# One ring of row buffers in the last stage, and three shared chunks in the list stage, in a transformer block on one core

## The chip, the cores and the metric

The kernel runs on 1 core of one Trainium2 chip. The metric is the device time of one execution in microseconds (us). The core has five engines with queues of their own: PE (TensorE, matmuls), DVE (VectorE), ACT (ScalarE), POOL (GpSimd) and SP (SyncE, which issues transfers). ACT and POOL issue transfers too.

## The reference, cut to what matters

One post-norm block over x of shape (2, 2048, 512), 4096 tokens in all:

```python
x = layernorm(x + attention(x))        # 32 heads of 16, 8 key heads, rotary
scores = sqrt(softplus(x @ gate_w.T))  # 8 experts, the 2 best by scores + gate_b
y = sum over the 2 picked e:  (cw * silu(x @ w1[e].T) * (x @ w3[e].T)) @ w2[e].T
z = (silu(x @ sw1.T) * (x @ sw3.T)) @ sw2.T      # the shared expert, every token
out = layernorm(x + y + z)
```

Inner width of an expert is 352.

## The kernel before, in words

The program is a row of stages, each a block at whose end all engines meet: `project`, `attend`, `mix` (output projection, first norm, router), `last_lists`, `routed_experts`, `finish_tokens`. The change touches the last three.

The shared expert works on chunks of 512 tokens, eight of them, in the order `sh.order` (chunks 6 and 7 first, whose halves are still in SBUF; then 0 to 5). Below, "chunk j" is the j-th of that order. Each chunk is three *products* V = 3j, 3j+1, 3j+2 (inner columns 128, 128, 96). For one V: PE runs `gate_up` (16 matmuls, L1194, on the chunk's `halves`), ACT `silu` (L1216), DVE `product` (L1231), ACT `split_high` (L1223), DVE `split_low` (L1237), and PE `down` (8 matmuls, L1207), which adds into `ps_y`. PE's order is gate_up(V), then down(V-2). So gate_up(V) needs product V-2, and down(V-2) needs split_low V-2, which DVE runs right after product V-1. The first `down` of a chunk also needs `ps_y` free: DVE must have run `finish` of the chunk before (four adds, L1739 or L1337).

`last_lists` (L1264) runs chunks 0 and 1 on PE, ACT and DVE, while POOL writes the token lists and gathers rows for the first six tiles. DVE adds x1 (loaded by SP into `sh.x1`), and SP stores the sum into `total0` (L1287). `routed_experts` (L1355) runs 72 tiles of 128 rows; POOL adds each result into `total0` or `total1` with an indirect transfer (L1418) and at the stage's end waits until all have landed (L1438).

`finish_tokens` (L1616) runs chunks 2 to 7 (products 6 to 23) and the last norm of all eight. The sum of a chunk is `total0` + `total1` + shared result: SP loads `total0` rows (1 MB, L1662, L1664, L1671), POOL issues a transfer that adds `total1` rows onto them in SBUF (L1678, L1682; "accumulate" below). Chunks 0 and 1 go into `res`, both counted on the one semaphore `res_added`; the others into a ring of four `x1` buffers, and `finish` adds `ps_y` to a ring buffer and writes to one of two `res` buffers. Then per chunk: `measure` on DVE (bn_stats L1748, bn_aggr L1752), `root` on ACT (Sqrt, L1700, with a table load before it and one before the next silu), `scale` on DVE (L1756, L1759), and a 1 MB store by ACT (L1705; the last chunk in four pieces, L1710). Which V a step follows is written by hand: chunks 0 and 1 are measured at V = 7 and 8, chunk j from 2 on is finished at 3j+4, measured at 3j+5 and scaled at 3j+6. Within one V, DVE runs product(V), split_low(V-1), then finish, scale, measure. `measure` of chunks 0 and 1 begins with this wait, and `finish` with these:

```python
dve.wait_ge(res_added, EARLY * 16)                          # measure, j < EARLY
dve.wait_ge(sh.down_done, (j + 1) * sh.UN)                  # finish
dve.wait_ge(total_added[m % RING], (m // RING + 1) * 16)
dve.wait_ge(stored[j % 2], j // 2 * 16)
```

SP's order in this stage: six loads at once, then for each later chunk a wait for `up_ready`, a load of halves (two buffers, taken in turn), and, from chunk 6 on, a wait for `y_read` and a load of `total0` rows.

Of the kernel before, what the change touches and what calls it, by code (L numbers as in the profile page):

```python
# [26 lines left out]
P = 128  # L27
# [654 lines left out]


# [468 lines left out]
class Shared:  # L1152
# [6 lines left out]
    def __init__(self, nc, ctx, sem, keep, B, T):  # L1159
# [3 lines left out]
        self.nc, self.w13, self.w2, self.halves = nc, keep["w13"], keep["w2"], keep["halves"]  # L1163
        self.order = [*LATE, *(c for c in range(B * T // CH) if c not in LATE)]
        self.x1 = [sb(f"x1n{i}", [P, SUB, C], F32) for i in range(2)]
        self.halves_loaded = [sem(f"s_halves_loaded{i}") for i in range(2)]
# [16 lines left out]

    def gate_up(self, pe, V):
        j, m = V // self.UN, V % self.UN
        i0, ni = MI[m]
        if m == 0 and j >= len(LATE):
            pe.wait_ge(self.halves_loaded[j % 2], (j - len(LATE)) // 2 * 16 + 16)
        if V >= 2:
            pe.wait_ge(self.hid_ready, V - 1)  # L1190
        for which, ps, ready in ((0, self.ps_g, self.gate_ready), (1, self.ps_u, self.up_ready)):
            for k in range(KC):
                for h in range(2):
                    last = self.nc.tensor.matmul(ps[V % 2][0:ni, :], self.w13[:, which, k, E * INTER + i0:E * INTER + i0 + ni],  # L1194
                                                 self.halves[j % 2][:, h, k, :], start=(k == 0 and h == 0),
                                                 stop=(k == KC - 1 and h == 1))
            last.then_inc(ready, 1)
# [66 lines left out]
def last_lists(nc, sem, d, keep, sh, B, T):  # L1264
# [3 lines left out]
    LAST = len(LATE) * sh.UN  # L1268
    rt, picks, logits = keep["route"], keep["picks"], keep["logits"]
    with ExitStack() as ctx:  # L1270
# [6 lines left out]
        def _(sp):  # L1277
            for j in range(2):
                sp.dma_start(sh.x1[j][:, :, :], rows(d["x1"], sh.order[j])).then_inc(sh.x1_loaded[j], 16)
            for stored in keep["halves_stored"]:  # L1280
                sp.wait_ge(stored, (NT // SUB - len(LATE)) // 2 * 16)
            for j in range(2):
                sp.wait_ge(sh.up_ready, (j + 1) * sh.UN)
                sp.dma_start(sh.halves[j][:, :, :, :], d["x1_halves"][sh.order[j + 2]]).then_inc(sh.halves_loaded[j], 16)
            for j in range(2):
                sp.wait_ge(sh.y_read, (j + 1) * SUB)
                sp.dma_start(rows(d["total0"], sh.order[j]), sh.x1[j][:, :, :]).then_inc(base_stored, 16)  # L1287
# [44 lines left out]
        def _(dve):  # L1332
            def finish(j):
                dve.wait_ge(sh.down_done, (j + 1) * sh.UN)
                dve.wait_ge(sh.x1_loaded[j], 16)
                for s in range(SUB):
                    nc.vector.tensor_tensor(sh.x1[j][:, s, :], sh.ps_y[s][:, :], sh.x1[j][:, s, :], ALU.add)\  # L1337
# [8 lines left out]
            for V in range(2, LAST):  # L1346
                sh.product(dve, V)
                sh.split_low(dve, V - 1)
                if V == sh.UN + 1:
                    finish(0)  # L1350
            sh.split_low(dve, LAST - 1)
            finish(1)


def routed_experts(nc, sem, d, keep, sh):  # L1355
# [8 lines left out]
    with ExitStack() as ctx:  # L1364
# [24 lines left out]
        y_added = [sem(f"y_added{i}") for i in range(2)]  # L1389
# [16 lines left out]
        def _(pool):  # L1406
            def add_rows(n, r):

                par = r % 2
                if isinstance(n, int) and n == 0 and r < 2:  # L1410
                    if par == 0:
                        pool.wait_ge(keep["base_stored"], 32)
# [24 lines left out]
            for i in range(2):  # L1437
                pool.wait_ge(y_added[i], NTILE // 2 * 16)  # L1438
# [175 lines left out]
def finish_tokens(nc, sem, d, keep, sh, B, T, out):  # L1614
# [3 lines left out]
    EARLY = len(LATE)  # L1618
    FIRST, END = EARLY * sh.UN, NCHUNK * sh.UN
    with ExitStack() as ctx:  # L1620
# [5 lines left out]
        res = [sb(f"res{i}", [P, SUB, C]) for i in range(2)]  # L1626
        x1 = [*sh.x1, *(sb(f"x1n{i}", [P, SUB, C]) for i in range(2))]
        RING = len(x1)
# [3 lines left out]
        x1_loaded = [*sh.x1_loaded, *(sem(f"fin_x1_loaded{i}") for i in range(2))]  # L1632
        total_added = [sem(f"fin_total_added{i}") for i in range(RING)]
        res_loaded, res_added = sem("fin_res_loaded"), sem("fin_res_added")
# [3 lines left out]
        stored = [sem(f"fin_stored{i}") for i in range(2)]  # L1638
        block = ctx.enter_context(nc.Block())


        def due(V, first_at, early_at):
            found = []
            for j in range(NCHUNK):
                at = FIRST + early_at + j if j < EARLY else sh.UN * j + first_at
                if at == V:
                    found.append(j)
            return found

        def to_finish(V):  # L1650
            return [j for j in range(EARLY, NCHUNK) if sh.UN * j + 4 == V]

        def to_measure(V):
            return due(V, 5, 1)

        def to_scale(V):
            return due(V, 6, 2)

        @block.sync
        def _(sp):  # L1660
            for j in range(EARLY):
                sp.dma_start(res[j][:, :, :], rows(d["total0"], sh.order[j])).then_inc(res_loaded, 16)  # L1662
            for m in range(RING):
                sp.dma_start(x1[m][:, :, :], rows(d["total0"], sh.order[EARLY + m])).then_inc(x1_loaded[m], 16)  # L1664
            for j in range(EARLY + 2, NCHUNK):
                sp.wait_ge(sh.up_ready, (j - 1) * sh.UN)
                sp.dma_start(sh.halves[j % 2][:, :, :, :], d["x1_halves"][sh.order[j]]).then_inc(sh.halves_loaded[j % 2], 16)
                m = j - EARLY
                if m >= RING:
                    sp.wait_ge(sh.y_read, (j - RING + 1) * SUB)  # L1670
                    sp.dma_start(x1[m % RING][:, :, :], rows(d["total0"], sh.order[j])).then_inc(x1_loaded[m % RING], 16)  # L1671

        @block.gpsimd
        def _(pool):

            pool.wait_ge(res_loaded, EARLY * 16)
            for j in range(EARLY):
                pool.dma_start(res[j][:, :, :], rows(d["total1"], sh.order[j]), accum_op=ALU.add).then_inc(res_added, 16)  # L1678
            for m in range(NCHUNK - EARLY):

                pool.wait_ge(x1_loaded[m % RING], (m // RING + 1 + (1 if m % RING < EARLY else 0)) * 16)
# [177 lines left out]
```

## Time and profile before

| what | value |
|---|---|
| time, median of 3 runs | 3647.26 us (3644.06 to 3651.76) |
| the profiled execution's own time | 3644.04 us |
| its span, first to last instruction | 3642.2 us |
| PE busy | 3448.3 us (95%) |
| DVE, ACT, POOL busy | 3029.2 us (83%), 2576.5 us (71%), 523.0 us (14%) |
| mean granted TensorE clock | 0.969 |
| `last_lists`, first instruction to that of the next stage | 3098.9 to 3148.1 us |
| `routed_experts` | 3148.1 to 3497.05 us |
| `finish_tokens` | 3497.05 to 3642.2 us, 145.15 us |

The page's first part gives busy time by engine over the whole span, of which attention takes most; the three stages that the change touches are the last 15% of it. They are read from the time-ordered views: the timeline of each engine, the waits in a stretch, and the landing times of transfers by source line. Times there are us from the span's start.

### The profile page before, as it was taken

What the parts mean: (1) busy time and instruction counts of PE and PEld (TensorE: products, weight loads), DVE (VectorE), ACT (ScalarE), POOL (GpSimd) and SP (SyncE); (2) the same over time, 40 slices, a digit from 0 to 9 for tenths busy, and PEclk for the clock granted to TensorE, in tenths of its full rate; (3) what the DMA queues carried; (4) which work ended last, traced back from release to release, by engine and by line L of the source; (5) the groups of instructions that cost most, each with busy time, mean ns of one, the idle gap of its engine ahead of it and who ended that gap; (6) DMA issues with size and microseconds to landing.
All of it is one profiled execution on the core that took longest, in us unless ns stands there. A gap on an engine that the chain in (4) does not pass through costs nothing. (4 is left out here: it accounts for less than half of the span.)

```text
span 3642.2 us, 72626 instructions
## 1 busy us (share of the span) xinstructions
PE 3448.3 (95%) x28702; PEld 1532.2 (42%) x28703; DVE 3029.2 (83%) x3331; ACT 2576.5 (71%) x4774; POOL 523.0 (14%) x607
## 2 busy tenths in 40 slices
PE   8949999999999999999999999999999898799968
PEld 5623333333333333333333333333333355577734
DVE  4558999999999999999999999999999356455526
ACT  2206888888888888888888888888888745233322
POOL 3340111001001000100010010001001013455520
PEclk9967999999999999999999999999999998899988
DMA  4562111102101010201111020102101165466685
GB/s 134 150 188 79 37 37 30 23 14 57 27 15 46 25 29 14 57 14 26 34 39 23 15 62 13 23 15 62 23 14 46 47 237 191 119 116 113 114 187 164
DMA packets 123829, 242.07 MB, mean 66 GB/s; under 512 B 29696, under 2 KB 33184, under 8 KB 120448
## 3 DMA queue, kind: packets, MB, share of 16 engines
q1 hardware_dynamic: 71808, 116.89, 11.8%
q0 software_dynamic: 37360, 89.41, 10.5%
q10 hardware_dynamic: 14352, 31.46, 2.4%
q8 instruction: 217, 3.56, 0.4%
q14 instruction: 92, 0.75, 0.1%
HBM read 136.13 MB, written 100.47 MB: 65 GB/s over the span
## 5 line engine op out<-in xcount | busy, mean ns | idle before, releaser
L638 DVE TENSOR_REDUCE blockmax<-ps_m 128x2 f32<-128x1024 f32 x2048 | 2494.1, 1225 | 105.7 <-PE ps_m L532 84.7
L625 ACT ACTIVATE probs<-ps_s 128x512 f32<-128x512 f32 x4096 | 2222.7, 596 | 426.6 <-PE ps_s L564 398.0
L532 PE MATMUL ps_m<-kT,qT 48*128 48x512 f32 x4096 | 1493.7, 458 | 52.3 <-DMA qT<-scratch_q_parts 34.1
L564 PE MATMUL ps_s<-qT,kT 50*128 50x512 f32 x4096 | 1524.6, 450 | 18.3 <-ACT probs L625 18.3
L578 PE MATMUL ps_o<-probs,vs 128*32 128x256 f32 x16384 | 1299.3, 392 | 0.0
L564 PEld LDWEIGHTS ps_s<-qT,kT 50*128 50x128 f32 x4096 | 624.0, 186 | 863.3 <-ACT probs L625 801.3
L578 PEld LDWEIGHTS ps_o<-probs,vs 128*32 128x32 f32 x16384 | 330.6, 108 | 735.7 <-ACT probs L625 362.4
L532 PEld LDWEIGHTS ps_m<-kT,qT 48*128 48x128 f32 x4096 | 598.1, 188 | 92.7 <-DVE blockmax L638 55.7
L421 POOL COPY vs<-v_all 128x256 f32<-128x256 f32 x64 | 25.5, 399 | 2207.5 <-PE ps_o L578 2195.3
L1022 PE MATMUL ps_w<-wo,attnT 128*128 128x512 f32 x256 | 125.3, 637 | 13.3 <-DMA gate<-in_gate_wT 13.3
L1418 POOL DMA_INDIRECT scratch_total<-moe_y,moe_entry x72 | 114.2, 1586 | 145.7 <-ACT moe_y L1526 71.2
L158 PE MATMUL ps_q<-wqkv,xt 128*128 128x512 f32 x256 | 117.5, 603 | 12.9 <-DMA xt<-in_xT 12.9
L187 ACT ACTIVATE qk<-ps_q 128x512 f32<-128x512 f32 x32 | 19.1, 597 | 148.5 <-PE ps_kv L158 148.5
L1569 DVE TENSOR_TENSOR moe_xl<-ps_mx,moe_xh 128x512 f16<-128x512 f32 x72 | 49.8, 692 | 76.8 <-ACT moe_xh L1532 76.8
L1480 PE MATMUL ps_my<-w,moe_high 128*128 (+1 forms) x216 | 93.9, 435 | 3.4 <-issue 1.9
L1544 ACT CAST moe_high<-ps_mh 128x384 fp32r<-128x384 f32 x72 | 34.2, 474 | 83.9 <-PE ps_mh L1467 83.9
L251 DVE TENSOR_TENSOR prod<-qk,rope 128x320 f32<-128x320 f32 x32 | 15.8, 492 | 93.3 <-ACT v_all L189 93.3
L1457 PE MATMUL ps_mg<-w,moe_xh 128*128 x288 | 87.7, 315 | 1.6 <-DVE moe_xl L1569 1.6
L1457 PE MATMUL ps_mg<-w,moe_xl 128*128 x288 | 87.7, 315 | 0.0
L1457 PE MATMUL ps_mu<-w,moe_xh 128*128 x288 | 87.2, 313 | 0.0
L1457 PE MATMUL ps_mu<-w,moe_xl 128*128 x288 | 87.0, 313 | 0.0
L1480 PE MATMUL ps_my<-w,moe_low 128*128 (+1 forms) x216 | 85.6, 396 | 0.0
(206 smaller groups left out, 2215.9 us busy)
## 6 DMA issues: line engine op xcount, KB each, us to landing
qT<-scratch_q_parts SPq DMA_DIRECT2D x384, 64.0 KB, 2.2
scratch_q_parts<-stage SPq DMA_DIRECT2D x32, 512.0 KB, 6.2
kT<-scratch_k_parts SPq DMA_DIRECT2D x96, 128.0 KB, 4.7
scratch_total<-zero POOLq DMA_DIRECT2D x36, 256.0 KB, 8.6
xt<-in_xT SPq DMA_DIRECT2D x8, 1024.0 KB, 5.4
scratch_attnT<-result SPq DMA_DIRECT2D x256, 32.0 KB
attnT<-scratch_attnT SPq DMA_DIRECT2D x8, 1024.0 KB, 8.4
x<-in_x SPq DMA_DIRECT2D x32, 256.0 KB, 3.5
```

Source lines behind the costliest of these rows:

```text
L158: last = nc.tensor.matmul(ps[u % 2][:, 0:w], xt[i][:, k, s * P:(s + 1) * P], wqkv[:, k, at:at + w], start=(k == 0), stop=(k == KC - 1))
L532: last = nc.tensor.matmul(ps[:, side, :], qT[r][rows, u * P:(u + 1) * P], kT[kr][rows, kb * CH:(kb + 1) * CH], start=True, stop=True)
L564: nc.tensor.matmul(ps_s[q % RING][:, :], kT[r // NCH % 2][rows, s * P:(s + 1) * P], qT[r % NQ][rows, x // 2 * CH:(x // 2 + 1) * CH], start ...
L578: last = nc.tensor.matmul(ps_o[32 * j:32 * j + 32, h * CH // 2:(h + 1) * CH // 2], vs[par][:, s, :], probs[s % NR][:, j * CH + h * CH // 2 ...
L625: nc.scalar.activation(probs[s % NR][:, j * CH:(j + 1) * CH], ps_s[q % RING][:, :], ACT.Exp).then_inc(probs_ready, 1)
L638: nc.vector.reduce_max(blockmax[rr % 2][:, :, u, kb], ps[:, :, :], AX.X).then_inc(max_scores_read, 1)
L1022: last = nc.tensor.matmul(ps_w[front % NW][:, :], attnT[i][:, k, s * P:(s + 1) * P], wo[:, k, :], start=(k == 0), stop=(k == KC - 1))
L1418: pool.indirect_dma_start(out=d[f"total{par}"], out_offset=at, in_=y[r % YR][:, :], in_offset=None, compute_op=ALU.add).then_inc(y_added[p ...
L1457: last = nc.tensor.matmul(ps[r % 2][:, 0:INTER], part[r % 2][:, c * P:(c + 1) * P], w13[:, which, c, bass.ds(e * INTER, INTER)], start=(c ...
L1480: last = nc.tensor.matmul(ps_y[:, :], part[r % 2][0:ni, m * P:(m + 1) * P], w, start=(m == 0 and part is high), stop=(m == PARTS - 1 and p ...
L1544: nc.scalar.copy(high[r % 2][:, :], ps_h[:, 0:PARTS * P]).then_inc(high_ready, 1)
L1569: nc.vector.tensor_tensor(xl[r % 2][:, :], ps_x[r % 2][:, :], xh[r % 2][:, :], ALU.subtract).then_inc(x_split, 1)
```

## The change

Three shared chunks instead of two run in `last_lists` (products 0 to 8). There are four halves buffers: SP loads the halves of chunks 2 and 3 at that stage's start, of chunks 4 to 6 as buffers come free, and of chunk 7 in `finish_tokens`. x1 rows for the third chunk are loaded into the first x1 buffer once its store has landed. `routed_experts` waits for three base stores before its first addition; the wait at its end for all additions moves from POOL to SP's start of `finish_tokens`.

`finish_tokens` then runs products 9 to 23 and has one ring of four row buffers (*slots*). The table `COMES` gives the order p = 0 to 7 in which chunks pass through it, 0, 3, 1, 4, 2, 5, 6, 7, with the V at which each is measured; finish is one V earlier, scale one V later. SP loads `total0` into slot p % 4, POOL adds `total1`, DVE adds `ps_y` in place (chunks 3 to 7), measures and scales in place, and ACT stores from it. Loads and stores of a slot count on one semaphore, so the load of p waits for the store of p-4.

```diff
@@ last_lists, SP
+            for j in (0, 1):
+                sp.dma_start(x1[j][:, :, :], rows(d["x1"], sh.order[j])).then_inc(sh.x1_loaded[j], 16)
+            sh.load_halves(sp, d, 2)
+            sh.load_halves(sp, d, 3)
+            for j in range(BESIDE_CHUNKS):
                 sp.wait_ge(sh.up_ready, (j + 1) * sh.UN)
-                sp.dma_start(sh.halves[j][:, :, :, :], d["x1_halves"][sh.order[j + 2]]).then_inc(sh.halves_loaded[j], 16)
-            for j in range(2):
+                sh.load_halves(sp, d, j + HALVES)
                 sp.wait_ge(sh.y_read, (j + 1) * SUB)
-                sp.dma_start(rows(d["total0"], sh.order[j]), sh.x1[j][:, :, :]).then_inc(base_stored, 16)
+                sp.dma_start(rows(d["total0"], sh.order[j]), x1[j % 2][:, :, :]).then_inc(base_stored, 16)
+                if j + 2 < BESIDE_CHUNKS:
+                    sp.wait_ge(base_stored, (j + 1) * 16)
+                    sp.dma_start(x1[j % 2][:, :, :], rows(d["x1"], sh.order[j + 2])).then_inc(sh.x1_loaded[j % 2], 16)
...
@@ routed_experts, POOL
-            for i in range(2):
-                pool.wait_ge(y_added[i], NTILE // 2 * 16)
...
@@ finish_tokens
+    COMES = ((0, FIRST + 2), (3, 3 * sh.UN + 5), (1, 3 * sh.UN + 6), (4, 4 * sh.UN + 5), (2, 4 * sh.UN + 6),
+             (5, 5 * sh.UN + 5), (6, 6 * sh.UN + 5), (7, 7 * sh.UN + 5))
+    RING = 4
...
+            for i in range(2):
+                sp.wait_ge(keep["y_added"][i], keep["n_tiles"] // 2 * 16)
+            for p, (j, _) in enumerate(COMES):
+                if p >= RING:
+                    sp.wait_ge(moved[p % RING], p // RING * MOVES)
+                sp.dma_start(rows_of[p % RING][:, :, :], rows(d["total0"], sh.order[j])).then_inc(moved[p % RING], 16)
+                if p == 3:
+                    sp.wait_ge(sh.up_ready, (EARLY + 1) * sh.UN)
+                    sh.load_halves(sp, d, EARLY + 4)
...
+            for p, (j, _) in enumerate(COMES):
+                pool.wait_ge(moved[p % RING], p // RING * MOVES + 16)
+                pool.dma_start(rows_of[p % RING][:, :, :], rows(d["total1"], sh.order[j]), accum_op=ALU.add)\
+                    .then_inc(added[p % RING], 16)
```

How SP's transfers stand, from the list stage on (`base_rows` are the x1 buffers, `halves` and `shared_halves` the four halves buffers). Before, in `last_lists`:

```order
L1279 DMA shared_x1n0<-scratch_x1 128x4x512
L1279 DMA shared_x1n1<-scratch_x1 128x4x512
L1284 DMA halves0<-scratch_x1_halves 128x4096
L1284 DMA halves1<-scratch_x1_halves 128x4096
L1287 DMA scratch_total0<-shared_x1n0 128x4x512
L1287 DMA scratch_total0<-shared_x1n1 128x4x512
```

Now, in `last_lists`, SP's queue in the changed kernel:

```order
L1290 DMA base_rows0<-scratch_x1 128x4x512
L1290 DMA base_rows1<-scratch_x1 128x4x512
L1190 DMA shared_halves2<-scratch_x1_halves 128x4096
L1190 DMA shared_halves3<-scratch_x1_halves 128x4096
L1190 DMA halves0<-scratch_x1_halves 128x4096
L1297 DMA scratch_total0<-base_rows0 128x4x512
L1300 DMA base_rows0<-scratch_x1 128x4x512
L1190 DMA halves1<-scratch_x1_halves 128x4096
L1297 DMA scratch_total0<-base_rows1 128x4x512
L1190 DMA shared_halves2<-scratch_x1_halves 128x4096
L1297 DMA scratch_total0<-base_rows0 128x4x512
```

There are five more transfers, and SP's last one, the third base store, follows the third chunk's adds.

DVE in the middle of `finish_tokens`, from the product after one `finish` up to the next `finish` (`fin_res` is the result buffer, L1748 measure, L1759 scale, L1739 finish). Before, for every chunk from 2 on:

```order
L1231 TENSOR_TENSOR fin_hid<-fin_u,fin_gated 96x512
L1237 TENSOR_TENSOR fin_low<-fin_hid,fin_high 128x512
L1748 BN_STATS fin_stats<-fin_res 128x6 x4
L1752 BN_AGGR fin_meanvar<-fin_stats 128x2 x4
L1231 TENSOR_TENSOR fin_hid<-fin_u,fin_gated 128x512
L1237 TENSOR_TENSOR fin_low<-fin_hid,fin_high 96x512
L1756 RECIPROCAL fin_rstd<-fin_std 128x4
L1759 TENSOR_SCALAR fin_res<-fin_res,fin_meanvar,fin_rstd 128x512 x4
L1231 TENSOR_TENSOR fin_hid<-fin_u,fin_gated 128x512
L1237 TENSOR_TENSOR fin_low<-fin_hid,fin_high 128x512
L1739 TENSOR_TENSOR fin_res<-fin_y,shared_x1n 128x512 x4
```

Now, on DVE between the finish of chunk 3 and that of chunk 4 (`fin_rows` is a slot, L1742 measure, L1753 scale, L1733 finish):

```order
L1240 TENSOR_TENSOR fin_hid<-fin_u,fin_gated 96x512
L1246 TENSOR_TENSOR fin_low<-fin_hid,fin_high 128x512
L1742 BN_STATS fin_stats<-fin_rows 128x6 x4
L1746 BN_AGGR fin_meanvar<-fin_stats 128x2 x4
L1240 TENSOR_TENSOR fin_hid<-fin_u,fin_gated 128x512
L1246 TENSOR_TENSOR fin_low<-fin_hid,fin_high 96x512
L1750 RECIPROCAL fin_rstd<-fin_std 128x4
L1753 TENSOR_SCALAR fin_rows<-fin_rows,fin_meanvar,fin_rstd 128x512 x4
L1742 BN_STATS fin_stats<-fin_rows 128x6 x4
L1746 BN_AGGR fin_meanvar<-fin_stats 128x2 x4
L1240 TENSOR_TENSOR fin_hid<-fin_u,fin_gated 128x512
L1246 TENSOR_TENSOR fin_low<-fin_hid,fin_high 128x512
```

A second measure (of p = 2, chunk 1) now stands between two products; its scale follows chunk 4's finish. The same holds between the finishes of chunks 4 and 5, with p = 4 (chunk 2).

## Rows read from the trace of the kernel before

**Rows 1.** Waits from 3480 to 3645 us: total, times, longest.

```profile
PE fin_y L1207 <- DVE fin_low L1237: 23.9, 3, 20.9
DVE fin_stats L1748 <- DMA fin_res<-scratch_total: 21.9, 1, 21.9
...
PE fin_y L1207 <- DVE fin_res L1739: 5.7, 1, 5.7
```

**Rows 2.** Timeline, end of routed_experts and start of finish_tokens: start us, us, what.

```profile
3487.28 1.55 POOL L1418 DMA_INDIRECT scratch_total<-moe_y,moe_entry  x1 [2.01 <-DVE moe_y L1565]
...
3497.05 0.91 SPq L1662 DMA_DIRECT2D fin_res<-scratch_total  x2
...
3503.54 0.69 DVE L1231 TENSOR_TENSOR fin_hid<-fin_u,fin_gated 128x512 f32<-128x512 f32 x1 [6.34 <-PE fin_u L1194]
...
3505.72 2.74 POOL L1678 DMA_DIRECT2D fin_res<-scratch_total  x2 [16.89 <-DMA fin_res<-scratch_total]
...
3530.19 2.48 DVE L1748 BATCH_NORM_STATS2 fin_stats<-fin_res 128x6 f32<-128x512 f32 x4 [21.91 <-DMA fin_res<-scratch_total]
...
3535.83 0.68 DVE L1237 TENSOR_TENSOR fin_low<-fin_hid,fin_high 128x512 fp32r<-128x512 f32 x1
```

**Rows 3.** Landing times by line: L1662, L1671 (loads), L1705 (stores), L1678, L1682 (accumulates).

```profile
DMA to landing us min/median/max: 5.6/6.8/8.0
...
DMA to landing us min/median/max: 7.5/8.5/9.5
...
DMA to landing us min/median/max: 4.2/4.8/13.4
...
DMA to landing us min/median/max: 14.6/19.1/23.6
...
DMA to landing us min/median/max: 10.8/26.8/29.0
```

**Rows 4.** Stretches: PE, PEld, DVE, ACT, POOL busy; then PEclk, DMA share, GB/s.

```profile
3549.00:3553.00 4.00, 1.41 (x7) 0.57 (x5) 0.00 (x0) 2.10 (x3) 0.00 (x0) 1.00 1.07 332
3553.00:3557.00 4.00, 0.88 (x2) 0.82 (x3) 3.51 (x6) 0.00 (x0) 0.00 (x0) 0.59 0.95 388
```

**Rows 5.** The chain that ended last, finish_tokens, three `down` of PE: start us, us.

```profile
3556.12 3.75 PE fin_y L1207 x8
...
3601.05 1.87 PE fin_y L1207 x8
...
3606.38 1.87 PE fin_y L1207 x8
```

**Rows 6.** DVE's timeline, one steady chunk of finish_tokens, and its last product.

```profile
3602.96 2.48 DVE L1739 TENSOR_TENSOR fin_res<-fin_y,fin_x1n 128x512 f32<-128x512 f32 x4 [0.52 <-PE fin_y L1207]
...
3607.68 2.46 DVE L1748 BATCH_NORM_STATS2 fin_stats<-fin_res 128x6 f32<-128x512 f32 x4
...
3612.70 0.69 DVE L1231 TENSOR_TENSOR fin_hid<-fin_u,fin_gated 128x512 f32<-128x512 f32 x1 [2.28 <-ACT fin_gated L1216]
...
3614.11 1.92 DVE L1759 TENSOR_SCALAR fin_res<-fin_res,fin_meanvar,fin_rstd 128x512 f32<-128x512 f32 x4
...
3622.48 0.69 DVE L1231 TENSOR_TENSOR fin_hid<-fin_u,fin_gated 96x512 f32<-96x512 f32 x1 [1.03 <-issue]
```

**Rows 7.** Timeline: last_lists ends and routed_experts begins; then attend ends, mix begins.

```profile
3135.84 2.48 DVE L1337 TENSOR_TENSOR shared_x1n<-early_y,shared_x1n 128x512 f32<-128x512 f32 x4 [3.48 <-PE early_y L1207]
3138.35 0.37 SPq L1287 DMA_DIRECT2D scratch_total<-shared_x1n  x1
...
3142.78 0.97 POOL L1260 DMA_INDIRECT moe_x<-scratch_x,moe_entry  x1 [0.75 <-POOL moe_entry L1251]
3148.10 1.09 PE L1451 MATMUL ps_mx<-identf,moe_x 128*128 128x128 f32 x4 [12.30 <-PEq L1270]
...
2900.91 0.28 SPq L384 DMA_DIRECT2D scratch_sums<-result  x1
2902.58 0.20 POOL L732 MEMSET route_ones<- 128x128 f32 x1 [76.44 <-POOLq L305]
```

More of the change, by code:

```diff
@@ L1653, in to_measure @@
         def to_measure(V):
-            return due(V, 5, 1)
+            return [(p, j) for p, (j, at) in enumerate(COMES) if at == V]
         def to_scale(V):
-            return due(V, 6, 2)
+            return [(p, j) for p, (j, at) in enumerate(COMES) if at + 1 == V]
         @block.sync
         def _(sp):
[L1661 to L1664, printed above, removed]
@@ L1696, in _, with root @@
             act.wait_ge(eps_set, 1)
-            def root(j):
-                act.wait_ge(var_ready, (j + 1) * SUB)
-                nc.scalar.activation(std[j % 2][:, :, 0], meanvar[j % 2][:, :, 1], ACT.Sqrt, bias=eps[:, :]).then_inc(std_ready, 1)
-            def store(j):
-                if j < NCHUNK - 1:
-                    act.wait_ge(out_ready, (j + 1) * SUB)
-                    act.dma_start(rows(out, sh.order[j]), res[j % 2][:, :, :]).then_inc(stored[j % 2], 16)
+            def root(p):
+                act.wait_ge(var_ready, (p + 1) * SUB)
+                nc.scalar.activation(std[p % 2][:, :, 0], meanvar[p % 2][:, :, 1], ACT.Sqrt, bias=eps[:, :]).then_inc(std_ready, 1)
@@ L1706, in store @@
+            def store(p, j):
+                if p < NCHUNK - 1:
+                    act.wait_ge(out_ready, (p + 1) * SUB)
+                    act.dma_start(rows(out, sh.order[j]), rows_of[p % RING][:, :, :]).then_inc(moved[p % RING], 16)
                     return
                 for s in range(SUB):
-                    act.wait_ge(out_ready, j * SUB + s + 1)
+                    act.wait_ge(out_ready, p * SUB + s + 1)
                     at = sh.order[j] * CH + s * P
-                    act.dma_start(out[at:at + P, :], res[j % 2][:, s, :]).then_inc(stored[j % 2], 16)
@@ L1726, in _ @@
-            act.wait_ge(stored[0], NCHUNK // 2 * 16)
-            act.wait_ge(stored[1], (NCHUNK // 2 + SUB - 1) * 16)
+                    act.dma_start(out[at:at + P, :], rows_of[p % RING][:, s, :]).then_inc(moved[p % RING], 16)
+            for V in range(FIRST, END + 5):
+                if V < END:
+                    sh.silu(act, V)
+                if FIRST < V <= END:
+                    sh.split_high(act, V - 1)
+                for p, j in to_measure(V):
+                    root(p)
+                for p, j in to_scale(V - 1):
+                    store(p, j)
@@ L1772, in _, with scale @@
[L1772 to L1779 removed]
+                    nc.vector.bn_aggr(meanvar[p % 2][:, s, :], stats[p % 2][:, s, :]).then_inc(var_ready, 1)
+            def scale(p):
+                dve.wait_ge(std_ready, p + 1)
+                nc.vector.reciprocal(rstd[p % 2][:, :, :], std[p % 2][:, :, :]).then_inc(rstd_ready, 1)
+                dve.wait_ge(rstd_ready, p + 1)
+                for s in range(SUB):
+                    nc.vector.tensor_scalar(rows_of[p % RING][:, s, :], rows_of[p % RING][:, s, :], meanvar[p % 2][:, s, 0:1],
+                                            rstd[p % 2][:, s, 0:1], ALU.subtract, ALU.mult).then_inc(out_ready, 1)
@@ L1782, in n_tiles @@
+            for V in range(FIRST, END + 5):
+                if V < END:
+                    sh.product(dve, V)
+                if FIRST < V <= END:
+                    sh.split_low(dve, V - 1)
+                for p, j in to_finish(V):
+                    finish(p, j)
+                for p, j in to_scale(V):
+                    scale(p)
+                for p, j in to_measure(V):
+                    measure(p, j)
 def n_tiles(tokens):
```

129 lines of the change are left out of this document (36 added, 93 removed).

## The prediction

> **What bounds the kernel now.** I read the table of times, then the waits of the last two stages, then the timelines around the longest of them. Times below with "s" are counted from 3497.05, where `finish_tokens` begins [rows 2].
>
> The waits show that the last stage is not held by work. DVE waits 21.9 us, once, for the two accumulates of chunks 0 and 1 to land, and PE waits 20.9 us for the split_low behind that measure, then 5.7 us for the first `finish` [rows 1]. The steady part is PE's: two `down` that follow each other start 3601.05 and 3606.38, 5.33 us apart, so a product costs 5.33 us, 1.87 for its `down` and 3.46 for its gate_up [rows 5]. The first product stands at s = 6.5 [rows 2]. Eighteen products without a stall would put the last one at 6.5 + 2 x 3.46 + 15 x 5.33 = 93.4; it stands at 3622.48, s = 125.4 [rows 6]. So 32 us of the stage's 145.15 are stalls and their after-effects. From the last product to the end of the span are 3642.2 - 3622.48 = 19.7 us.
>
> In the list stage PE has nothing to do for 12.3 us before the next stage [rows 7]: POOL's lists and gathers end last, at 3143.75, and the next stage begins 4.35 us behind them. At the end of the attention, where SP's last transfer is the last thing that happens (2901.19), the next stage begins 1.39 us behind it [rows 7]. Two prices, then, for a stage's end: 4.35 behind POOL, 1.39 behind SP.
>
> **The change, part by part.** Durations come from the profiled execution, whose own time of 3644.04 is the base. It lies 3.2 below the median of the three runs, at their low end.
>
> *Third chunk in the list stage.* Three products x 5.33 = 16.0 us more on PE. DVE's last adds end 3138.32 before [rows 7], so 3154.3 now, and SP's third base store, behind them, is issued by 3154.7. With SP last the next stage begins 1.39 later, 3156.1: **+8.0**. With 4.35 it would be +11.0, and it can't be under +6.6. I take 1.39 since the engine that ends last is then the same. POOL has 11 us until it would end last again, which covers the two new 1 MB loads of halves at the start (5.6 to 8.0 us a load [rows 3]). SP's wait for the first base store holds back only the reload of x1 and the halves of chunks 5 and 6: store at 3129, at most 13.4 to land, load 9.5 [rows 3], so 3152, which is when the third adds begin. That is tight at those prices, and some 9 us early at the lower ones. The first addition in `routed_experts` comes many us into that stage, so its wait for a third store costs nothing.
>
> *Wait for the additions, from POOL to SP.* POOL's last addition is issued 3487.28 and ends 3488.83; the stage begins 8.2 us later [rows 2], as POOL waits for the landing. Without that wait, POOL's end plus 4.35 gives 3493.2: **-3.9**. If POOL's end of stage holds until the landing anyway it is 0, and at 1.39 it is -6.8. SP's loads now wait for the landing instead. By the same 4.35 that was 3492.7, so they don't start later than PE.
>
> *Last stage, 15 products for 18.* Without stalls the last product is at 6.5 + 2 x 3.46 + 12 x 5.33 = 77.4 and the end at 97.1. What stalls stay:
>
> The first wait is for slot 0 alone. Its load lands 5.6 after issue [rows 3], POOL issues at 5.9, and the accumulate lands 14.6 later, which is the smaller of L1678's two, the first in POOL's queue beside running loads, as this one is: 20.5. From such a landing to the end of the next split_low went 3530.19 to 3536.51, 6.3 us [rows 2], so down(11) can start at 26.8. PE, with product 11 done at 13.4, is ready for it at 13.4 + 2 x 5.33 = 24.1. Stall **2.7** (0 if the accumulate takes 10.8, 11.7 if 23.6).
>
> From there DVE is crowded: six products carry four measures where they carried two. A measure and the silu behind it (root and two table loads on ACT) hold DVE 3607.68 to 3612.70, 5.0; a product with its split_low takes 1.2, with reciprocal and scale 3.3, and finish 2.5 [rows 6]. Scale of p0, product, finish(3): 32.5, **0.4** behind PE. Then 1.2, measure p1 5.0, 3.3, measure p2 5.0, 1.2, finish(4) 2.5: 50.7. PE, from 32.5, is ready for down(15) after three products, 48.5. Stall **2.2**. Then scale 2.1, 1.2, 5.0, 3.3, 5.0, 1.2, finish(5) 2.5: 71.0, while PE is ready for down(18) at 66.7. That alone is 4.3.
>
> But finish(5) also needs slot 1 a second time: store, load, accumulate in a row. ACT can issue the store of p1 only behind the root of p2, at 45. The store lands in 4.2 alone, in 13.4 beside an accumulate [rows 3]; the accumulate of p4 runs then. I take 9.5, the price of a 1 MB load in such company (L1671), so 54.5; the load at the lower 7.5, 62.0; POOL's accumulate in 10.8, 73.1 with its reaction. Finish ends at 75.6, a stall of 8.9. After a wait of 5.7 us the granted clock was 0.59 of full, 1.2 GHz for part of the stretch [rows 4], and the next `down` took 3.75 for 1.87 [rows 5]: 1.9 more, **10.8** in all. Between 4.3 (transfers in time) and 20.5 (13.4, 9.5, 14.6).
>
> Slot 2 turns in time: its store goes out behind the root of p3, at 57, and 9.5, 7.5 and 10.8 later p6 is there, 85. PE, from down(18) at 75.6, is ready for down(21) three products later, 91.6, so finish(6) must begin by 89. Slot 3 has a chunk's time more. Stage: 97.1 + 2.7 + 0.4 + 2.2 + 10.8 = 113.2 for 145.15, **-32.0**.
>
> Sum: 3644.04 + 8.0 - 3.9 - 32.0 = **3616.1**.
>
> **The rivals.**
>
> *Transfers in time.* The store of p1 lands in its 4.2 and the rest as above or sooner, so that DVE's crowding, 4.3, is all of the third stall and the clock stays up: -6.5, **3609.6**. For it: four of seven stores took 4.8 or less, as the median says [rows 3]. Against it: p4's accumulate is issued just ahead of that store.
>
> *Three queues at once.* While p5's accumulate runs, SP loads p6 and ACT stores p2 and p3. An accumulate took 10.8 at best and 14.6 beside one busy queue, 3.8 more; beside two, 18.4, that is +7.6, **3623.7**. The Trainium skill, DMA: Bandwidth & Descriptors, section Queues, rings and completion order, speaks against this change in that way: a DMA engine goes round the queues that have work, packet by packet, so a third busy queue takes a third of it. By equal turns the store beside one accumulate should at most double, yet it went from 4.2 to 13.4 [rows 3]; the trace bears out the sharing, not the equal parts.
>
> *The ends of stages don't give.* Both cost 4.35 and POOL's end holds to the landing: +11.0 and 0, together 6.9 more, **3623.0**.
>
> *Slower: PE stays at the lower clock.* The stalls at products 11, 12, 15 and 18 come 16 us apart; before there were two, then none. If the clock falls at the first and doesn't come back until after the third, products 11 to 20 cost twice 5.33 as the one `down` of 3.75 for 1.87 did [rows 5]: +53, **3669**. It decides from the seventh such product on: 27.9 of gain plus the 7.3 us that 0.2% is make 35.2, or 6.6 x 5.33. Against it: 2.7 and 2.2 are short beside the 5.7 that showed a fall [rows 1, 4], and the chain has 1.87 again after it [rows 5].
>
> **How the numbers follow.** The forecast has 0.45, transfers in time 0.25, three queues 0.18, the ends of stages 0.07, slower 0.03. The last 0.02 is for the upper prices all at once (+11.0, 0, first stall 11.7, third 20.5: about 3642), no change that could be told: a measurement here can tell about 0.2%, 7.3 us. So faster 0.95, same 0.02, slower 0.03. The lower bounds together (+6.6, -6.8, stalls 0, 2.2, 4.3) give 3602; 3603 to 3631 takes in all but the slow case and the sum of the upper prices.
>
> **What would show it.** Right: the next stage some 8 us later than 3148.1; `finish_tokens` some 113 us long; the wait for the first accumulate a few us; one PE wait of about 9 us before a `down` that waits for finish(5), with DVE waiting for `fin_added1`. Wrong: no such wait (in time), a wait near 17 us with p5's accumulate over 18 (three queues), a granted clock near 0.5 through the middle of the stage (slower), or the list stage ending behind POOL or behind the reload of x1.

## The result, and the profile after

The changed kernel takes 3615.19 us (median of 4 runs, 3612.70 to 3622.99) beside 3647.66 (median of 4) for the kernel before: a ratio of 0.9917, 95% interval 0.9901 to 0.9933. The profiled execution took 3612.70, its span is 3610.9. Most of the gain is in the last stage, as the forecast of 3616.1 had it; the terms inside that stage came out differently.

The ends of the two earlier stages, in the timeline of the changed kernel:

```profile
3095.72 0.93 SPq L1290 DMA_DIRECT2D base_rows<-scratch_x  x2
...
3149.08 2.48 DVE L1350 TENSOR_TENSOR base_rows<-early_y,base_rows 128x512 f32<-128x512 f32 x4 [3.48 <-PE early_y L1216]
3151.59 0.36 SPq L1297 DMA_DIRECT2D scratch_total<-base_rows  x1
3152.40 1.08 PE L1462 MATMUL ps_mx<-identf,moe_x 128*128 128x128 f32 x4 [3.36 <-PEq L1279]
...
3491.82 1.55 POOL L1431 DMA_INDIRECT scratch_total<-moe_y,moe_entry  x1 [2.01 <-DVE moe_y L1576]
3498.47 2.66 SPq L1671 DMA_DIRECT2D fin_rows<-scratch_total  x4
```

The list stage, from SP's first load of x1 rows to the next stage's first matmul, is 56.7 us long; before it was 3148.10 - 3098.89 = 49.2. That is +7.5, and PE's idle time at its end is 3.36 where it was 12.30 [rows 7]. The next stage begins 0.45 behind the end of SP's last issue (3151.95). From POOL's last addition to the last stage's first load are 6.65 us, before 9.77 [rows 2]: -3.1. The last stage takes 3610.9 - 3498.47 = 112.4 for 145.15: -32.7. Together -28.3. The profiled executions differ by 31.3; the other 3 lie ahead of the change's first stage, which began 3.2 earlier here. That is a difference between executions: in the runs below this stage begins anywhere from 3090.2 to 3111.0 us. So stages are compared below, and ratios only for the whole.

The waits of the changed kernel, 3485 to 3612 us (total, times, longest):

```profile
DVE fin_hid L1240 <- ACT fin_gated L1225: 11.5, 5, 2.4
...
DVE fin_stats L1742 <- DMA fin_rows<-scratch_total: 7.1, 1, 7.1
PE fin_y L1216 <- DVE fin_rows L1733: 7.0, 2, 4.6
...
PE fin_y L1216 <- DVE fin_low L1246: 6.1, 2, 4.2
...
DVE fin_rows L1733 <- DMA fin_rows<-scratch_total: 0.5, 1, 0.5
```

They answer to [rows 1]. DVE's wait for the first landing has gone from 21.9 to 7.1, PE's wait behind it from 20.9 to 4.2. In place of one wait of 5.7 for a finish there are two, 2.4 and 4.6. The first row is not new: five times DVE waits some 2.3 us for a silu that ACT runs late, behind a root and a table load, and before it did so as often and as long:

```profile
DVE fin_hid L1231 <- ACT fin_gated L1216: 11.4, 5, 2.3
```

The last row decides on the third stall: when DVE came to chunk 5's finish, the rows were missing for only 0.5 us. Its turn of slot 1 (store, load, accumulate), and DVE and PE behind it, in the timeline:

```profile
3546.06 0.38 ACTq L1705 DMA_DIRECT2D out<-fin_rows  x1
3554.27 9.46 SPq L1671 DMA_DIRECT2D fin_rows<-scratch_total  x2
3560.38 1.28 POOL L1682 DMA_DIRECT2D fin_rows<-scratch_total  x1 [13.82 <-DMA fin_rows<-scratch_total]
3570.17 2.48 DVE L1733 TENSOR_TENSOR fin_rows<-fin_y,fin_rows 128x512 f32<-128x512 f32 x4 [0.51 <-DMA fin_rows<-scratch_total]
...
3572.80 0.76 PE L1216 MATMUL fin_y<-w,fin_high 128*128 128x512 f32 x1 [4.63 <-DVE fin_rows L1733]
```

Store 8.2, load 6.1 to POOL's issue, accumulate 9.8 to DVE's start: 24.1. What a wait of over 4 us does to the clock, in stretches (columns as in [rows 4]):

```profile
3522.47:3526.47 4.00, 0.15 (x1) 0.15 (x2) 1.69 (x8) 3.68 (x6) 0.00 (x0) 1.00 1.13 207
3526.47:3530.47 4.00, 4.00 (x12) 2.60 (x13) 4.00 (x8) 0.00 (x0) 0.00 (x0) 0.60 1.13 206
...
3570.47:3574.47 4.00, 1.67 (x4) 1.42 (x5) 3.96 (x9) 0.67 (x1) 0.50 (x1) 0.65 0.95 365
3574.47:3578.47 4.00, 4.00 (x10) 1.84 (x10) 4.00 (x11) 0.00 (x0) 1.01 (x1) 0.50 0.53 83
```

PE stood still for most of the first stretch and for the first 2.3 us of the third. Behind the wait of 4.2 the granted clock was still 1.00 when PE began again at 3526.32, and 0.50, which is 1.2 GHz, from 3527.32 to 3530.32. In the wait of 4.6 it fell while PE still stood: it was 0.50 from 3571.80 to 3572.75. The `down` behind the wait of 4.2 took 2.99 and the next gate matmuls 2.67 for 1.89: 1.9 lost. Behind 4.6 they took 3.75 and 2.96: 2.9 lost. Behind the wait of 2.4 nothing was lost.

### The profile page after: what moved, and what is told of

Same layout as the page of the kernel before. It is cut to its first block and busy times, and to the rows that moved or that the text cites. A ratio compares the mean times of both kernels' runs of the same rounds, so it can differ in the third digit from the quotient of the medians.

```text
span 3610.9 us, 72628 instructions
## 1 busy us (share of the span) xinstructions
PE 3444.5 (95%) x28702; PEld 1527.1 (42%) x28703; DVE 3028.4 (84%) x3331; ACT 2578.2 (71%) x4774; POOL 523.1 (14%) x607
## 5 line engine op out<-in xcount | busy, mean ns | idle before, releaser
L1431 POOL DMA_INDIRECT scratch_total<-moe_y,moe_entry x72 | 114.2, 1586 | 154.2 <-ACT moe_y L1537 84.7
L1468 PE MATMUL ps_mg<-w,moe_xh 128*128 x288 | 87.7, 315 | 1.6 <-DVE moe_xl L1580 1.6
L1468 PE MATMUL ps_mg<-w,moe_xl 128*128 x288 | 87.7, 315 | 0.0
```

Of the source, the lines that this page charges most:

```text
L1431: pool.indirect_dma_start(out=d[f"total{par}"], out_offset=at, in_=y[r % YR][:, :], in_offset=None, compute_op=ALU.add).then_inc(y_added[p ...
L1468: last = nc.tensor.matmul(ps[r % 2][:, 0:INTER], part[r % 2][:, c * P:(c + 1) * P], w13[:, which, c, bass.ds(e * INTER, INTER)], start=(c ...
```

## The experiments

Stage lengths are from the profiled execution: last stage from its first load to the span's end. "s" counts from that load. Ratios are to the kernel before on the same chip.

| kernel | last stage | ratio, 95% |
|---|---|---|
| before / changed | 145.15 / 112.4 | 0.9917 (0.9901 to 0.9933) |
| wait back on POOL | 116.1 | 0.9942 (0.9923 to 0.9961) |
| two chunks beside the lists | 122.9 | 0.9945 (0.9930 to 0.9961) |
| before, own semaphores | 134.9 | 0.9975 (0.9960 to 0.9989) |
| first measure later | 110.05 | 0.9920 (0.9904 to 0.9937) |
| eight buffers | 111.55 | 0.9914 (0.9899 to 0.9930) |
| first measure later, eight buffers | 112.1 | 0.9931 (0.9914 to 0.9949) |
| roots on POOL | 114.2 | 0.9946 (0.9930 to 0.9961) |
| all together | 127.0 | 0.9957 (0.9944 to 0.9971) |
| chunk 2 behind chunk 5 | 111.4 | 0.9915 (0.9901 to 0.9929) |
| the same, roots on POOL | 108.7 | 0.9921 (0.9906 to 0.9936) |
| the same, eight buffers, paced | 108.85 | 0.9921 (0.9906 to 0.9936) |
| later loads held | 119.4 | 0.9934 (0.9915 to 0.9952) |

### The parts undone

**The wait back on POOL.**

```diff
@@ routed_experts, POOL
             for r in range(U - BEHIND, U):
                 add_rows(BODIES - 1, r)
+            for i in range(2):
+                pool.wait_ge(y_added[i], NTILE // 2 * 16)
...
@@ finish_tokens, SP
-            for i in range(2):
-                sp.wait_ge(keep["y_added"][i], keep["n_tiles"] // 2 * 16)
```

> The change, with the wait for the two kinds of additions back behind POOL's last addition in routed_experts. Theory (POOL's wait for the landing was on the path, and its move is worth what the traces show: 9.77 us from the last addition's issue to the last stage before, 6.65 after): the gap is 9.8 again, the last stage itself stays 112.4 long, the time rises by 3.1, 3618.3. Rival (the gap is only run-to-run, or POOL's end of stage holds to the landing anyway): gap 6.7, time 3615.2.

```profile
3507.48 1.55 POOL L1431 DMA_INDIRECT scratch_total<-moe_y,moe_entry  x1 [2.01 <-DVE moe_y L1578]
...
3517.03 1.46 SPq L1671 DMA_DIRECT2D fin_rows<-scratch_total  x3
...
3592.32 1.89 DVE L1733 TENSOR_TENSOR fin_rows<-fin_y,fin_rows 128x512 f32<-128x512 f32 x3 [3.97 <-DMA fin_rows<-scratch_total]
```

In this timeline the gap is 9.55, so the move is worth 2.9 to 3.1. The last stage was not 112.4 but 116.1, though from its first load on no instruction was edited: the same turn of slot 1 took 27.6 (store of p1 issued at s = 47.7, chunk 5's finish at 75.3), and DVE waited 4.0 for it. How long the three transfers take differed here by 3.5, where the wait at the third stall is 4.6. By the ratios, 0.9942 and 0.9917, this kernel is some 9 us behind the changed one; their intervals overlap.

**Two chunks beside the lists.**

```diff
-BESIDE_CHUNKS = 3
+BESIDE_CHUNKS = 2
...
+    COMES = ((0, FIRST + 2), (2, 2 * sh.UN + 5), (1, 2 * sh.UN + 6), (3, 3 * sh.UN + 5), (4, 4 * sh.UN + 5),
+             (5, 5 * sh.UN + 5), (6, 6 * sh.UN + 5), (7, 7 * sh.UN + 5))
...
```

> The change, with two chunks beside the lists and not three; ring, order of products and the wait stay. Both theories: the list stage is 7.5 shorter and the last stage has three products more, 16.0. Theory (the stalls in the middle come from the third chunk's measure, which crowds DVE, and not from the ring): the waits of PE before the third and fourth finish fall from 2.4 and 4.6 to 2.4 at most in all, and the slow matmuls behind them go too, some 7.5; last stage about 121, time 3615 to 3617. Rival (the ring's order makes them, two chunks or three): the same stalls, last stage 128, time 3623.7.

The list stage took 49.4 and the last one 122.9; the run's median was 3616.47. One of the two places where two measures stand between two finishes is left, with waits of PE of 3.5 and 2.4 at most, and the theory has it. So the third chunk takes 10.5 from the last stage, not 16, and costs 7.3 in the list stage: by these two executions it is worth 3. By the ratios, 0.9945 and 0.9917 on different chips, it would be some 10, with intervals that just overlap, so its worth is known no better than that.

**Before, with a semaphore for each first accumulate** (the loads count on two semaphores that stand at 2 and 1 by then).

```diff
-            pool.wait_ge(res_loaded, EARLY * 16)
             for j in range(EARLY):
+                pool.wait_ge(res_loaded[j], 16 + 2 - j)
...
-                    dve.wait_ge(res_added, EARLY * 16)
+                    dve.wait_ge(res_added[j], 16)
```

> The kernel before, with a semaphore of its own for each of the two first accumulates, so that the measure of chunk 0 waits for the first alone. Theory (the order is what cost: chunk 1's accumulate lies ahead of all others and its measure follows one product later): DVE's wait of 21.9 splits into about 13 and 5, the second measure still ends at s = 36, and the last stage is 2 to 5 shorter, 140 to 143. Rival (the shared semaphore was the loss): PE's wait of 20.9 falls to 12, and the stage is 9 shorter, 136. Third: nothing, 145.

```profile
3529.27 2.47 DVE L1749 BATCH_NORM_STATS2 fin_stats<-fin_res 128x6 f32<-128x512 f32 x4 [10.67 <-DMA fin_res<-scratch_total]
...
3537.79 2.46 DVE L1749 BATCH_NORM_STATS2 fin_stats<-fin_res 128x6 f32<-128x512 f32 x4
...
3554.77 1.88 DVE L1740 TENSOR_TENSOR fin_res<-fin_y,shared_x1n 128x512 f32<-128x512 f32 x3 [7.20 <-DMA out<-fin_res]
```

The theory fell: the stage is 10.2 shorter, as the rival had it. The first measure begins at s = 20.6 and the second at 29.1 without a wait, so the second accumulate had landed by then, earlier than the theory held. (Part of it is that POOL's first accumulate no longer waits for chunk 1's load; it was issued at s = 6.0 and not 8.7.) A wait of 7.2 follows, for the store out of chunk 0's `res` buffer, into which the first finish writes. The kernel before has the same wait, of 5.5; the ring's finish adds in place and has none:

```profile
3553.49 2.48 DVE L1739 TENSOR_TENSOR fin_res<-fin_y,shared_x1n 128x512 f32<-128x512 f32 x4 [5.48 <-DMA out<-fin_res]
```

With this the gain of 32.7 splits into steps, each from one execution: own semaphores 10.2, ring and order 12.0 (134.9 to 122.9), third chunk 10.5. Inside the second step the ring, the order and the adding in place were not taken apart.

### The row on DVE

**The first measure one product later.**

```diff
-    COMES = ((0, FIRST + 2), (3, 3 * sh.UN + 5), (1, 3 * sh.UN + 6), (4, 4 * sh.UN + 5), (2, 4 * sh.UN + 6),
+    COMES = ((0, FIRST + 3), (3, 3 * sh.UN + 5), (1, 3 * sh.UN + 6), (4, 4 * sh.UN + 5), (2, 4 * sh.UN + 6),
```

> The change, with the first measure one product later (behind product 12 and not 11). Theory (from the landing at s = 21.5 on, DVE's row of measures, scales and finishes sets the end, so PE's wait of 4.2 before its down of product 11 is given back in the middle anyway): that wait goes, the later waits of 2.4 and 4.6 grow by about as much together, the last stage is 111 to 112.5, time 3614 to 3615. Rival (the first stall costs by itself, with the slow matmuls behind it): 4.2 and 1.9 less, last stage 106.3, time 3609.

Between the two: 110.05. PE's wait of 4.2 was gone, but a wait of 4.1 came at chunk 4's finish, with the granted clock down to 0.50 behind it, which had been 2.4 without a loss. The stall was moved and half given back.

**Eight row buffers.**

```diff
-    RING = 4
+    RING = 8
...
+        rows_of = [*(sb(f"rows{i}", [P, SUB, C]) for i in range(4)),
+                   *(keep["w13"][:, which, :, at:at + 2 * C].bitcast(F32) for which in range(2) for at in (0, 2 * C))]
...
-                if p >= RING:
-                    sp.wait_ge(moved[p % RING], p // RING * MOVES)
+                if p >= 4:
+                    sp.wait_ge(loaded[p % 4], 16)
```

> The change, with eight row buffers, four of them laid over weights of the routed experts that the last stage no longer needs, so that no load waits for a store. The fourth finish of the stage (chunk 5) begins at s = 71.7 in the changed kernel, 0.5 after DVE came free; with the wait put back it began at 75.3, 4.0 after. Theory (DVE's row sets it and the ring's three transfers end at about the same time, a little later in some executions): DVE doesn't wait for it any more, it begins at 71.2, and the last stage is 111.5 to 112, 0.5 less than in the changed kernel. Rival (the ring sets it): it begins at 62 to 65 and the stage falls to 105. Other rival (eight accumulates in a row take longer, and the early ones with them): first landing after s = 21.5 by 2 or more, stage 114.

DVE did not wait for chunk 5's rows, its finish began at s = 71.1, the stage took 111.55, as expected. In the changed kernel's profiled execution the ring is worth the 0.5 that DVE waited for it; the two stages differ by 0.9.

**Both edits.**

> The first measure one product later and eight row buffers. Theory (the two are apart: the first gave 2.4 of the stage, the second takes away the 1.6 that DVE waited for chunk 5's rows there): last stage 108 to 109, PE's waits for finish 2 to 3 each at the second and third place, time 3608. Rival (the ring was no limit): 110.

```profile
3525.84 2.48 DVE L1735 TENSOR_TENSOR fin_rows<-fin_y,fin_rows 128x512 f32<-128x512 f32 x4 [2.95 <-DMA fin_rows<-scratch_total]
```

A miss, 112.1. With eight buffers the four later loads start at s = 13.4, beside the first accumulates; chunk 3's rows come at 30.8 where finish had begun by 27.6.

**Roots on POOL** for p = 0 to 5: DVE makes a guess (`half` is variance plus eps), POOL takes three Newton steps, between accumulates, in the order of the last lines (a: accumulate, r: root).

```diff
+                    step(nc.gpsimd.tensor_tensor, sq[i][:, :], guess[i][:, :], guess[i][:, :], ALU.mult)
+                    step(nc.gpsimd.tensor_tensor, sq[i][:, :], sq[i][:, :], half[i][:, :], ALU.mult)
+                    step(nc.gpsimd.tensor_scalar, sq[i][:, :], sq[i][:, :], -0.5, 1.5, ALU.mult, ALU.add)
...
+            for what, p in zip("aaaarrarrarara", (0, 1, 2, 3, 0, 1, 4, 2, 3, 5, 4, 6, 5, 7)):
+                (accumulate if what == "a" else root)(p)
```

> The change, with the root of the first six chunks taken on POOL (a guess from the bits by DVE, three Newton steps by POOL) in place of ACT, so that ACT loads no table between two silu. Theory (DVE's 2.3 us of waiting for silu behind each measure, for the root and a second table load on ACT, is what makes the row on DVE longer than PE's): those waits go; PE's waits of 4.2, 2.4 and 4.6 before its down of products 11, 15 and 18 fall to 2, 0 and at most 3 (the last by the ring); last stage 104 to 108, time 3607 to 3611. Rival (the landing of the first accumulate and the ring set the stalls, and DVE's waits lie beside them): last stage 111 to 113. Other rival (POOL's steps hold up its accumulates): stage over 113.

```profile
3567.44 0.20 POOL L1702 TENSOR_TENSOR fin_rstd<-fin_guess,fin_sq 128x4 f32<-128x4 f32 x1
3567.65 1.35 POOL L1684 DMA_DIRECT2D fin_rows<-scratch_total  x1
...
3579.20 2.48 DVE L1758 TENSOR_TENSOR fin_rows<-fin_y,fin_rows 128x512 f32<-128x512 f32 x4 [4.99 <-DMA fin_rows<-scratch_total]
```

A miss, 114.2, by the last of the rivals: chunk 5's accumulate stood behind the fourth root on POOL and went out as the last step of that root ended. The waits for silu were gone, but DVE waited 7.9 in all for roots, 3.5 us each on POOL, and 5.0 for the rows.

**All together:** the three edits, POOL in another order, and chunk 6's measure behind the last split_low.

```diff
-            for what, p in zip("aaaarrarrarara", (0, 1, 2, 3, 0, 1, 4, 2, 3, 5, 4, 6, 5, 7)):
+            for what, p in zip("aaaaraaaarrrrr", (0, 1, 2, 3, 0, 4, 5, 6, 7, 1, 2, 3, 4, 5)):
...
+             (5, 5 * sh.UN + 5), (6, 6 * sh.UN + 6), (7, 7 * sh.UN + 4))
```

> All together: roots of six chunks on POOL, first measure one product later, eight row buffers, and at the end the measure of chunk 6 behind the last split_low and the measure of chunk 7 ahead of chunk 6's scale. Theory: no stall of PE over 1 us in the last stage, whose length without stalls was worked out as 97.1; the end of the row gives 1 to 2 more; last stage 95 to 99, time 3598 to 3603. Rival (DVE has no room for four measures in six products even without the table loads: 4 x 2.9 + 4 x 2.1 + 2 x 2.5 + 6 x 1.2 = 32 of 32 us): one stall of 2 to 4 stays, stage 100 to 103, time 3604 to 3607.

```profile
3561.14 1.27 POOL L1688 DMA_DIRECT2D w<-scratch_total  x1 [6.75 <-DMA w<-scratch_total]
...
3565.52 0.20 POOL L1706 TENSOR_TENSOR fin_rstd<-fin_guess,fin_sq 128x4 f32<-128x4 f32 x1
3565.75 1.91 DVE L1790 TENSOR_SCALAR fin_rows<-fin_rows,fin_meanvar,fin_rstd 128x512 f32<-128x512 f32 x4 [19.53 <-POOL fin_rstd L1706]
```

The second root stood behind four accumulates in POOL's queue, each waiting for its load: DVE waited 19.5. It missed theory and rival and is the worst of all, 127.0, by the order of one queue.

**Chunk 2 behind chunk 5.**

```diff
+    COMES = ((0, FIRST + 3), (3, 3 * sh.UN + 5), (1, 3 * sh.UN + 6), (4, 4 * sh.UN + 5), (5, 5 * sh.UN + 5),
+             (2, 5 * sh.UN + 6), (6, 6 * sh.UN + 5), (7, 7 * sh.UN + 5))
```

> The first measure one product later, as before, and chunk 2's rows behind chunk 5's in the ring, measured behind product 21 and not 18, so that DVE has four measures in nine products where it had five. Theory (DVE's row between the first landing and the finish of chunk 5 sets the stalls in the middle): a measure with its scale, 8.3, leaves that row; chunk 5's finish begins at 60 to 62 where it was 69.9, PE's waits for it and for chunk 4's finish together fall below 3, and the last stage is 103 to 106 where it was 110.05; time 3603 to 3607. Rival (the ring sets it, since chunk 5 still waits for its rows): chunk 5's rows now come in the slot that turns first, so this rival gives the same there, but chunks 2 and 6 are late instead: finish of chunk 6 after 88, stage 108 to 111.

A miss, 111.4. Chunk 5's finish came at s = 66.2, waiting for PE alone, but the wait of 4.1 at chunk 4's finish stayed, as two measures still lie ahead of it, and chunk 6's finish began at 86.3, where it had been 86.9 with chunk 2 ahead of chunk 5 (the first measure later). The ring was 0.8 late there. What the middle won, the end gave back.

**The same order with two Newton steps on POOL; and with eight buffers, paced.**

```diff
-                for last in (False, False, True):
+                for last in (False, True):
```

```diff
-                    sp.wait_ge(loaded[p % 4], 16)
+                    sp.wait_ge(added[(p - 2) % 4], (p - 2) // 4 * 16 + 16)
```

> The same order, and the roots of six chunks on POOL in two Newton steps. Theory (table loads on ACT cost DVE 2.3 a measure, and with the order mended DVE has room, so little is left to win): 0 to 2 less than the order alone, last stage 102 to 105. Rival (the loads of tables were the loss): 97 to 100. Other rival (steps on POOL hold up accumulates, as they did when chunk 5's accumulate stood behind the fourth root): 107 or more.

> The same order with eight row buffers, each later load behind the landing of the accumulate two places ahead of it, so that no more than one load runs beside the early accumulates. Theory (with the order mended the ring of four is no limit): the same as the order alone to 1. Rival (stores and reloads still end last at chunk 2 or 6): 2 to 4 less, 101 to 103.

108.7 and 108.85. In the first, waits for POOL's roots (7.1) and for rows (6.6) took the place of 11.6 for silu, as the other rival had it. The second misses its theory by 1.5: it is 2.6 shorter than the order alone, the step that its rival gave for reloads that no longer wait for stores.

What these have in common is the row on DVE, from its first measure to its last scale, in the changed kernel:

```profile
3519.96 2.47 DVE L1742 BATCH_NORM_STATS2 fin_stats<-fin_rows 128x6 f32<-128x512 f32 x4 [7.11 <-DMA fin_rows<-scratch_total]
...
3605.71 1.92 DVE L1753 TENSOR_SCALAR fin_rows<-fin_rows,fin_meanvar,fin_rstd 128x512 f32<-128x512 f32 x4
```

It is 87.7 long, and 3.3 follow for the last store: 21.5 + 87.7 + 3.3 is the stage. It is a length of time and not of work: DVE is busy for 65.7 of it. In its first 52.7, up to the end of chunk 5's finish, DVE is busy for 38.8 and waits 11.5 for silu and 2.2 for all else; in the other 35.0 it is busy for 26.9 and waits for PE and ACT. Less DVE's waits for rows, it is 87.2 here, 87.2 with the wait back, 83.9 with the first measure later, 86.9 with eight buffers, 85.7 and 84.4 in the two orders that keep roots on ACT. Moving steps within it changed it by 3.3 at most. To make the same row start earlier is then the test:

**The later loads held.**

```diff
+                if p == 1:
+                    sp.wait_ge(moved[0], 16)
+                if p == 2:
+                    sp.wait_ge(added[0], 16)
                 sp.dma_start(rows_of[p % RING][:, :, :], rows(d["total0"], sh.order[j])).then_inc(moved[p % RING], 16)
```

> The change, with SP's second load held until the first has landed, and the third and fourth until the first accumulate has landed. Theory (formed on the runs before: from the first landing on, DVE's row of products, measures, scales and finishes sets the end, 87.7 us of it in the changed kernel, 84.4 to 91.2 in the runs that keep its work, so the stage is the landing, plus that row, plus 3.3 for the last store): with fewer transfers beside it the first accumulate lands at s = 13 to 17 and not 21.5, the row begins as much earlier, the last stage is 104 to 108 where it was 112.4, time 3607 to 3611. Rival (what is held comes late in turn): the first landing is early but DVE waits for chunk 3's or chunk 1's rows, the row grows by as much, 110 to 113. Other rival (an accumulate alone takes as long as one beside others): landing after 20, stage 112.

```profile
3519.36 2.47 DVE L1746 BATCH_NORM_STATS2 fin_stats<-fin_rows 128x6 f32<-128x512 f32 x4 [2.51 <-DMA fin_rows<-scratch_total]
...
3564.96 1.28 POOL L1686 DMA_DIRECT2D fin_rows<-scratch_total  x1 [13.57 <-DMA fin_rows<-scratch_total]
3565.09 0.38 ACTq L1709 DMA_DIRECT2D out<-fin_rows  x1
3565.77 4.89 SPq L1675 DMA_DIRECT2D fin_rows<-scratch_total  x2
...
3581.12 2.48 DVE L1737 TENSOR_TENSOR fin_rows<-fin_y,fin_rows 128x512 f32<-128x512 f32 x4 [12.70 <-DMA fin_rows<-scratch_total]
...
3583.75 0.77 PE L1216 MATMUL fin_y<-w,fin_high 128*128 128x512 f32 x1 [17.41 <-DVE fin_rows L1737]
```

The first half held: the first landing came at s = 16.9, and DVE was free for chunk 5's finish at 66.0, 5.2 before its time in the changed kernel. The row less its waits for rows is 86.1. But the accumulate of chunk 5's rows, issued at 62.5 just ahead of a store and two loads, took 16.2, DVE waited 12.7 for it, and the stage was 119.4. This profiled execution (3623.65) lies 10 above the kernel's median of 3613.18, so the turn is probably not always so long; the time is no better than the changed kernel's. The test does not settle whether the row alone sets the end, as the rows for chunk 5 came late in it.

None of these can be told from the changed kernel as faster: the best ratios, 0.9914 to 0.9921, have intervals that cover its 0.9917.

## Why the prediction was right in sum, and where its steps were not

- **List stage**, +8.0 said, +7.5 measured. SP's end of stage costs 0.45, not the 1.39 taken from the end of the attention; the third chunk itself took 16.4 for 16.0.
- **Wait moved**, -3.9 said, -3.1 measured, and 2.9 by undoing it. The stage begins 5.1 behind POOL's end, not 4.35.
- **First stall**, 2.7 said: PE waited 4.2, since the landing was at 21.5 and not 20.5 and PE was ready 0.4 earlier, and lost 1.9 more to the clock, which the term left out. Mis-sized by 3.4.
- **Second stall**, 0.4 and 2.2 said, 2.4 measured.
- **Third stall**, 10.8 said, 8.9 of it a wait: PE waited 4.6 and lost 2.9 to the clock. This step failed in its mechanism: "store, load, accumulate in a row" was to end 4.6 after DVE came free and ended 0.5 after. The turn took 24.1 for 9.5 + 7.5 + 10.8 = 27.8, and DVE came free at s = 71.2 and not 68.5. Chunk 5's finish began at 71.7, near the 73.1 of the forecast. But PE, late by the first stall, was ready for the `down` behind it at 69.7 and not 66.7: of the 4.3 that are missing from the wait, 3.0 are time that PE had lost already. The rival "transfers in time" named the bound that held here, DVE's crowding, at 4.3; it missed in that the store took 8.2 and not 4.2, and in that the clock did fall. With the wait back the turn took 27.6, PE waited 6.7, and the stage was 116.1, so the size of this stall is not settled by one execution.
- **Last stage**, -32.0 said, -32.7 measured. The errors at the first and the third stall, 3.4 more and 3.3 less, all but cancel. That the sum came so near is luck in part. For the rest the two hang together: where a later step waits for DVE or for rows and not for PE, a longer stall of PE ahead of it leaves less of the later one.
- **Three queues at once** did not occur in the changed kernel, where chunk 5's accumulate took 9.8 beside two stores and a load, and did when loads were held: 16.2, between the 10.8 of the forecast and the rival's 18.4. The Trainium skill, DMA: Bandwidth & Descriptors, section Queues, rings and completion order, has an engine go round the queues that have work; the second execution agrees with it in direction, the first shows that its effect can stay away with the same queues in use.
- **Slower** did not occur: between the first landing and the last finish but one the clock fell twice, and was back at 1.00 by s = 36 and by s = 80.
- The frame was too narrow: stalls of PE were summed, each with its cause, while from the first landing to the end of chunk 5's finish DVE waits for little but the silu behind its own measures. That does not show in the sum, but it fits what the runs show: taking away one stall gave back little of it (4.2 + 1.9 gone, 2.4 won, with the first measure later). That DVE also sets the last 35 us is not shown.

The table loads were priced from rows and came out as such: a root and the reload behind it keep DVE waiting 2.3. In the timeline of ACT the reload is this:

```profile
3578.58 0.30 ACT L1700 ACTIVATE fin_std<-fin_meanvar,fin_eps 128x4 f32<-128x4 f32 x1 [7.44 <-DVE fin_meanvar L1746]
...
3579.05 1.28 ACT L1225 ACT_TABLE_LOAD   x1 [0.17 <-issue]
3580.35 0.60 ACT L1225 ACTIVATE fin_gated<-fin_g 128x512 f32<-128x512 f32 x1
```

The Trainium skill, ScalarE: Activation LUTs, section What ACT_TABLE_LOAD costs, gives about 2.66 us for a switch, a load of 1.283 and a drain. The load agrees at 1.28; from the root's end to the silu are 1.47, and the measurement decides.

What stays open: what makes the same three transfers take 24.1 in one execution and 27.6 in another was not settled, nor how much of the gain is the third chunk's.

## What to carry to other kernels

When one engine's waits have been summed, add up the work of the engine that it waits for, with the waits that this work itself makes: in a stretch that they fill (here the 52.7 us from the first landing on), taking away a stall mostly moves it. Stalls in such a stretch do not simply add up: here 3.0 of the third one had been paid at the first. A cheap step placed behind an issue that waits for data in the same queue (here a root behind accumulates on POOL, 19.5 us) can cost more than all it saves. Work moved under another stage is worth what leaves the bound there: 10.5 less the 7.3 that it adds, not the 16 that PE works on it.

## What was not expected of the hardware

- At waits of PE of 4.1 to 4.6 us the granted clock fell to 0.50, but not at one place: in the changed kernel 1 us after PE had begun again behind 4.2, and in the last us of the wait of 4.6; also in the last us of the waits of 4.1 with the first measure later and with chunk 2 behind chunk 5. Behind 1.4 (chunk 2 behind chunk 5) and 2.4 (the changed kernel) it stayed at 1.00, yet with the wait back it was 0.61 in the 4 us behind a wait of 2.4.
- An accumulate of 1 MB took 9.0 to 20.8 us to land in the changed kernel, and the first one came 4.6 us earlier when two of the three loads beside it were held.
- A stage whose end is SP's issue was followed by the next one in 0.45 us here and in 1.39 at the end of the attention; behind POOL it was 4.35 and 5.1.
